# Residuals and half turns moved from GpSimd and VectorE to TensorE, Newton steps to VectorE, and one GpSimd product earlier

### Which function is being tuned?

```python
h = _L0_tok_ref(x, L0_tok_weight, L0_tok_bias)              # convolution, 9 taps
h = h + _L0_attn_ref(_layernorm(h), ...)                    # 8 heads of 16 dimensions
h = h + _L0_ffn_ref(_layernorm(h), ...)                     # one expert of 16 for each sequence
h = h + _L1_attn_ref(_layernorm(h), ...)                    # softmax attention, 8 heads of 64
h = h + _L1_ffn_ref(_layernorm(h), ...)                     # two experts of 8 for each token

def _fourier_attention(...):
    diff = q[:, :, :, None, :] - k[:, :, None, :, :]
    s = jnp.where(near0, R, jnp.sin(R * safe) / safe)
    score = jnp.prod(s, axis=-1)
    a4 = score ** 4
    attn = a4 / (jnp.sum(a4, axis=-1, keepdims=True) + EPS)
```

### Which lines change?

- Rests: TensorE forms in PSUM the argument times the identity less the pieces so far times minus the identity, and ScalarE copies the next piece from there. GpSimd's subtractions and the tile `left` go.
- Half turns: TensorE adds the argument and the half turns times a diagonal of -pi in PSUM; VectorE clips from PSUM.
- Newton step of the norms "in" and "ffn": GpSimd keeps the sum and the power; five small operations go to VectorE.
- GpSimd takes `ratios(i - 1)` ahead of the scaling of the denominator of head i.
- The output projection, the gate and the expert of a batch write to the bank `ATTEND`, no longer to `SIDE`; several places and waits move with that.

```diff
--- before.py
+++ after.py
...
@@ -119,9 +119,10 @@
 
 
         magic_col = sb("magic_col", [P, 2])
+        half_turn = sb("half_turn", [P, P])
+        minus_one = sb("minus_one", [P, P], BF16)
         prep = sb("prep", [P, 8, L])
         arg = [prep[:, 2 * s:2 * s + 2, :] for s in range(2)]
-        left = [prep[:, 4 + 2 * s:6 + 2 * s, :] for s in range(2)]
         turns = sb("turns", [P, 2, L])
         piece = [[sb(f"piece{s}_{p}", [P, 2, L], BF16) for p in range(NPIECE)] for s in range(2)]
 
...
@@ -313,9 +310,9 @@
             sp.wait_ge(op_mask, 16 * 4 * NOP)
             sp.wait_ge(op_one, NOP)
             for b in range(B):
-                for s, p in ((1, 0), (1, 1), (0, 0), (1, 2), (0, 1), (0, 2)):
+                for s, p in ((1, 0), (1, 1), (1, 2), (0, 0), (0, 1), (0, 2)):
                     store_piece(b, s, p)
-                for s, p in ((1, 0), (0, 0), (1, 1), (1, 2), (0, 1), (0, 2)):
+                for s, p in ((1, 0), (1, 1), (1, 2), (0, 0), (0, 1), (0, 2)):
                     sp.wait_ge(piece_out[s][p], 32 * b + 32)
                 for g in range(H):
                     load_operands(b * H + g)
...
@@ -375,17 +372,14 @@
                 nc.gpsimd.tensor_scalar(r, nr, -1.0, None, ALU.mult).then_inc(ln_ready[k], 1)
                 pool.wait_ge(s, n + 7)
 
-            def first_left(b, s):
-
-                pool.wait_ge(piece_made[s][0], b + 1)
-                nc.gpsimd.tensor_tensor(left[s][:, :, :], arg[s][:, :, :], piece[s][0][:, :, :], ALU.subtract).then_inc(left_made[s], 1)
-
-            def third_piece(b, s):
-
-                pool.wait_ge(piece_made[s][1], b + 1)
-                wait(pool, piece_out[s][2], 32 * b)
-                nc.gpsimd.tensor_tensor(piece[s][2][:, :, :], left[s][:, :, :], piece[s][1][:, :, :],
-                                        ALU.subtract).then_inc(piece_made[s][2], 1)
+            def inverse_std(k, b):
+
+                s = ln_step[k]
+                pool.wait_ge(agg_made[k], 2 * b + 2)
+                wait(pool, ln_ready[k], b)
+                nc.gpsimd.tensor_tensor(lnw[k][:, 0, :], agg[k][:, :, 1], eps_col[:, :], ALU.add).then_inc(s, 1)
+                pool.wait_ge(s, 6 * b + 1)
+                nc.gpsimd.tensor_tensor(lnw[k][:, 1, :], lnw[k][:, 0, :], pow_col[:, :], ALU.pow).then_inc(s, 1)
 
             def add_norm(b):
 
...
@@ -395,20 +389,11 @@
 
             def side(u):
                 ahead, step = (u + 4) // UB + 1, (u + 4) % UB
-                if 0 < ahead < B:
-                    if step == 4:
-                        layer_scale("in", ahead)
-                    if step == 11:
-                        first_left(ahead, 1)
-                    if step == 13:
-                        third_piece(ahead, 1)
-                        first_left(ahead, 0)
-                    if step == 15:
-                        third_piece(ahead, 0)
+                if 0 < ahead < B and step == 3:
+                    inverse_std("in", ahead)
                 behind, step = u // UB - 1, u % UB
-                if 0 <= behind < B:
-                    if step == 10:
-                        layer_scale("ffn", behind)
+                if 0 <= behind < B and step == 10:
+                    inverse_std("ffn", behind)
                 if u in (112, 124):
                     layer_scale("at", u // 124)
                 if u in (114, 126):
...
@@ -436,14 +421,14 @@
                 fold(num8, num[j], 2 * L).then_inc(num8_done, 1)
                 side(2 * i + 2)
 
+                if i:
+                    ratios(i - 1)
                 pool.wait_ge(scale_done, i + 1)
                 pool.wait_ge(den8_done, i + 1)
                 nc.gpsimd.tensor_tensor(den8, den8, scale_f, ALU.mult).then_inc(den_scaled, 1)
                 pool.wait_ge(den_scaled, i + 1)
                 fold(den_f[:, :, :], den8, L).then_inc(den_f_done, 1)
                 pool.wait_ge(den_f_done, i + 1)
-                if i:
-                    ratios(i - 1)
                 wait(pool, rec_done, 2 * i)
                 nc.gpsimd.tensor_tensor(den_pair[:, :], den_f[:, 0, :], den_f[:, 1, :], ALU.mult).then_inc(den_pair_done, 1)
                 pool.wait_ge(num8_done, i + 1)
...
@@ -543,13 +525,14 @@
 
                 act.wait_ge(arg_made[s], b + 1)
                 wait(act, piece_out[s][0], 32 * b)
+                wait(act, rest_made[s], 2 * b)
                 nc.scalar.copy(piece[s][0][:, :, :], arg[s][:, :, :]).then_inc(piece_made[s][0], 1)
 
-            def second_piece(b, s):
-
-                act.wait_ge(left_made[s], b + 1)
-                wait(act, piece_out[s][1], 32 * b)
-                nc.scalar.copy(piece[s][1][:, :, :], left[s][:, :, :]).then_inc(piece_made[s][1], 1)
+            def next_piece(b, s, p):
+
+                act.wait_ge(rest_made[s], 2 * b + p)
+                wait(act, piece_out[s][p], 32 * b)
+                nc.scalar.copy(piece[s][p][:, :, :], bank[SIDE].rearrange("p (s t) -> p s t", s=2)).then_inc(piece_made[s][p], 1)
 
             def half_turns(b):
 
...
@@ -586,22 +569,22 @@
                         first_piece(ahead, 1)
                     if at == (11, 1):
                         whole_turns(ahead)
-                    if at == (12, 3):
-                        second_piece(ahead, 1)
-                    if at == (12, 4):
+                    if at in ((11, 3), (12, 3)):
+                        next_piece(ahead, 1, at[0] - 10)
+                    if at == (14, 1):
                         first_piece(ahead, 0)
-                    if at == (14, 1):
-                        second_piece(ahead, 0)
+                    if at in ((15, 1), (15, 4)):
+                        next_piece(ahead, 0, 1 + at[1] // 4)
                 behind, at = u // UB - 1, (u % UB, place)
                 if 0 <= behind < B:
                     if at == (7, 4):
                         keep_turned("o", behind)
-                    if at in ((11, 1), (11, 3)):
+                    if at in ((12, 1), (12, 3)):
                         normalise("ffn", behind, place // 2)
                     if at == (13, 4):
                         keep_turned("ffn", behind)
                 if 1 <= behind <= B:
-                    if at == (0, 3):
+                    if at == (1, 2):
                         gate_exp(behind - 1)
                 if u in (113, 125) and place in (1, 3):
                     normalise("at", u // 125, place // 2)
...
@@ -801,20 +789,36 @@
             def aggregate(k, b, u):
 
                 dve.wait_ge(bst_made[k], 2 * b + u + 1)
-                wait(dve, ln_step[k], 7 * b)
+                if k in ("at", "mo"):
+                    wait(dve, ln_step[k], 7 * b)
                 nc.vector.bn_aggr(agg[k][:, u, :], bst[k][:, u, :]).then_inc(agg_made[k], 1)
 
-            def reduce_args(b):
-
-                dve.wait_ge(whole, b + 1)
-                wait(dve, left_made[0], b)
-                nc.vector.scalar_tensor_tensor(arg[0][:, :, :], turns[:, :, :], -PI, arg[1][:, :, :],
-                                               ALU.mult, ALU.add).then_inc(arg_step, 1)
+            def layer_scale(k, b, part):
+
+                w, m = lnw[k], agg[k][:, :, 0]
+                ve, y, t, t2, nmr, r, t3 = (w[:, i, :] for i in range(7))
+                q, n = ln_step[k], 6 * b
+                if part == 0:
+                    dve.wait_ge(q, n + 2)
+                    wait(dve, nrm_made[k], 2 * b)
+                    nc.vector.tensor_tensor(t, ve, y, ALU.mult).then_inc(q, 1)
+                    dve.wait_ge(q, n + 3)
+                    nc.vector.tensor_tensor(t2, t, y, ALU.mult).then_inc(q, 1)
+                elif part == 1:
+                    dve.wait_ge(q, n + 4)
+                    nc.vector.tensor_scalar(t3, t2, -0.5, 1.5, ALU.mult, ALU.add).then_inc(q, 1)
+                    dve.wait_ge(q, n + 5)
+                    nc.vector.tensor_tensor(r, t3, y, ALU.mult).then_inc(q, 1)
+                else:
+                    dve.wait_ge(q, n + 6)
+                    nc.vector.scalar_tensor_tensor(nmr, m, -1.0, r, ALU.mult, ALU.mult).then_inc(ln_ready[k], 1)
 
             def clip_args(b):
 
-                dve.wait_ge(arg_step, b + 1)
-                nc.vector.tensor_scalar(arg[0][:, :, :], arg[0][:, :, :], HALF_PI, -HALF_PI, ALU.min, ALU.max).then_inc(arg_made[0], 1)
+                dve.wait_ge(args_reduced, b + 1)
+                wait(dve, rest_made[0], 2 * b)
+                nc.vector.tensor_scalar(arg[0][:, :, :], bank[SIDE].rearrange("p (s t) -> p s t", s=2), HALF_PI, -HALF_PI,
+                                        ALU.min, ALU.max).then_inc(arg_made[0], 1)
 
             def divide_o(b, part):
 
...
@@ -835,14 +839,15 @@
 
                 hb = h[:, 2 * b:2 * b + 2, :]
                 dve.wait_ge(proj_done, 2 * b + 2)
-                nc.vector.tensor_tensor(hb, two(late_ps(b)[:, 0:L]), hb, ALU.add).then_inc(attn_added, 1)
+                dve.wait_ge(av_copied, min(b * H + H + 2, NHEAD))
```

(168 more changed lines are left out.)

### What does the profiler show before the change?

The page is one execution under the profiler, slowest core; times in us unless marked ns, Lnnn a source line. Parts: engine busy times, 40 slices in busy tenths (PEclk is TensorE's granted clock), DMA queues, the critical chain, the costliest instruction groups (busy, mean ns, idle before and its releaser), DMA issues.

```text
span 1491.7 us, 17307 instructions
## 1 busy us (share of the span) xinstructions
PE 1072.2 (72%) x4820; PEld 516.8 (35%) x4820; DVE 1209.6 (81%) x1560; ACT 1004.6 (67%) x1499; POOL 1140.9 (76%) x925
## 2 busy tenths in 40 slices
PE   4565766666676667676767676666677699999998
PEld 3112322222232223222322232212222466666666
DVE  0799999989988998899889998998999556564343
ACT  2676777777777777787777777777767566554332
POOL 3399899998998899899989998999979946542000
PEclk9999999999999999999999999999999899999999
DMA  2400000000000000000000000000000000000000
GB/s 69 100 8 25 11 6 20 15 9 7 23 14 8 7 24 12 8 6 21 12 8 12 18 13 6 13 18 9 7 5 1 2 1 3 1 1 1 8 8 15
DMA packets 29077, 20.79 MB, mean 14 GB/s; under 512 B 6572, under 2 KB 25622, under 8 KB 28982
## 3 DMA queue, kind: packets, MB, share of 16 engines
q1 hardware_dynamic: 28406, 19.43, 4.8%
q10 hardware_dynamic: 576, 0.26, 0.1%
HBM read 12.33 MB, written 7.34 MB: 13 GB/s over the span
## 4 chain that ended last, share of the span: by engine, by line
PE 39%; DVE 27%; issue 20%; ACT 7%; POOL 6%; SPq 1%; DVEq 0%; DMA 0%; POOLq 0%; ACTq 0%
DVE num L949 17%; PE pair L1332 11%; DVE rec_pair L963 6%; PE pair L1494 4%; PE pair L1482 4%; PE pair L1344 4%; PE pair L1174 3%; ACT den L647 2%; DVE den L956 2%; PE pair L1304 2%; PE pair L1429 2%; PE pair L1388 2%; PE pair L1402 2%; ACT pair L660 2%; POOL eight L441 1%
## 5 line engine op out<-in xcount | busy, mean ns | idle before, releaser
L1332 PE MATMUL pair<-q_op,k_op 10*128 10x512 bf16 x2048 | 532.5, 603 | 381.7 <-DVE num L949 306.5
L956 DVE SCALAR_TENSOR_TENSOR den<-pair,den 128x1024 f32<-128x1024 f32 x384 | 461.2, 1216 | 59.3 <-PE pair L1332 56.6
L660 ACT ACTIVATE pair<-pair 128x1024 f32<-128x1024 f32 x384 | 381.9, 1006 | 143.2 <-PE pair L1332 142.1
L949 DVE SCALAR_TENSOR_TENSOR num<-pair,num 128x1024 f32<-128x1024 f32 x384 | 443.0, 1198 | 27.0 <-ACT pair L660 27.0
L1332 PEld LDWEIGHTS pair<-q_op,k_op 10*128 10x128 bf16 x2048 | 96.7, 100 | 742.6 <-DVE num L949 422.2
L647 ACT ACTIVATE den<-pair 128x1024 f32<-128x1024 f32 x128 | 131.1, 1024 | 125.0 <-PE pair L1332 125.0
L441 POOL TENSOR_TENSOR eight<-eight 128x1024 f32<-128x1024 f32 x64 | 150.3, 2349 | 68.7 <-ACT eight L666 68.5
L419 POOL TENSOR_TENSOR head<-eight 128x512 f32<-128x512 f32 x128 | 162.9, 1273 | 10.0
L419 POOL TENSOR_TENSOR eight<-den 128x1024 f32<-128x1024 f32 x64 | 150.9, 2358 | 9.4 <-DVE den L956 9.4
L419 POOL TENSOR_TENSOR eight<-num 128x1024 f32<-128x1024 f32 x64 | 154.4, 2412 | 1.8 <-DVE num L949 1.8
L450 POOL TENSOR_TENSOR eight<-eight 128x1024 f32<-128x1024 f32 x64 | 150.7, 2355 | 0.0
(11 more groups left out here) (203 smaller groups left out, 1475.7 us busy)
## 6 DMA issues: line engine op xcount, KB each, us to landing
k_op<-k_pieces SPq DMA_DIRECT2D x256, 12.0 KB
q_op<-q_pieces SPq DMA_DIRECT2D x256, 12.0 KB
q_pieces<-piece SPq DMA_DIRECT2D x48, 64.0 KB, 1.5
k_pieces<-piece SPq DMA_DIRECT2D x48, 64.0 KB, 1.6
xs<-in_x SPq DMA_DIRECT2D x16, 64.0 KB, 2.6
w_sb<-in_w SPq DMA_DIRECT2D x1, 1024.0 KB
out<-h SPq DMA_DIRECT2D x4, 256.0 KB, 2.3
q_op<-in_q_rows SPq DMA_DIRECT2D x16, 40.0 KB
```

The costliest lines, as they stand in the source:

```text
L660: nc.scalar.activation(a[:, :], a[:, :], ACT.Sin).then_inc(act_done[c], 1)
L949: nc.vector.scalar_tensor_tensor(n, pair[PAIR[c]][:, :], scale, n, ALU.mult, ALU.mult).then_inc(taken[c], 1)
L956: nc.vector.scalar_tensor_tensor(d, pair[PAIR[c]][:, :], 1.0, d, ALU.mult, ALU.mult).then_inc(taken[c], 1)
L1332: mm = nc.tensor.matmul(a[:, t * 512:(t + 1) * 512], k_op[j][r:r + ROWS, lane, par * P:(par + 1) * P], q_op[j][r:r + ROWS, :, lane, :], st ...
```

### How long did it take before?

| What | Value |
|---|---|
| Time, median of 3 runs | 1490.39 us (1489.42 to 1491.78) |
| Profiled execution | 1493.49 us, span 1491.7 us |
| Busy TensorE (PE) | 1072.2 us, 72% |
| Busy VectorE (DVE) | 1209.6 us, 81% |
| Busy ScalarE (ACT) | 1004.6 us, 67% |
| Busy GpSimd (POOL) | 1140.9 us, 76% |

### What was expected?

VectorE was taken to set the pace in the 64-head stretch: 1490.4 us less 17 saved there plus 7 of delayed fills gave about 1480 us, 8 times in 10 between 1464 and 1497.

### Did it help?

The edit cost 6.3% of the run time.

The changed kernel takes 1585.59 us (median of 4 runs, 1581.53 to 1587.03) against 1489.91 us: the ratio is 1.0635, 95% interval 1.0613 to 1.0658. It is slower by 95.7 us. The profiled execution took 1581.53 us with a span of 1579.8 us.

What follows compares the result with a forecast made beforehand.

Steps and rivals of the forecast that it cites:

- saves 17 us: VectorE in the heads: net 2.4 us a batch less work, 17 us over seven batches.
- TensorE's new work delays fills by 7 us: Heads: new matmuls in the convolution's chain of waits delay fills, charged 1 us a batch, 7 us in all.
- Ten tiny operations, about 1.6 us a batch: VectorE: ten operations of two Newton steps, priced at an aggregate's 0.16 us each, add about 1.6 us a batch.
- TensorE: about 9 us a batch, of which 1 us is charged: Four float32 matmuls of 256 columns, four of 512, six bfloat16: about 9 us in five slots; 1 us charged for delayed fills.
- the strongest way to the other side: TensorE matmuls ahead of fills delay them 4.5 us a batch against 2.4 saved: about 1505 us; slower overall given 0.22.
- 2.4 us a batch saved on VectorE: VectorE's net saving in the heads: 4.05 us saved less about 1.6 us of tiny Newton operations.
- 4.05 us a batch saved on VectorE: VectorE: half-turn subtraction of 2.29 us removed, clip cut from 2.41 to about 0.65 us by reading PSUM.
- The start and the end as even: Before and after the heads: no gain or loss was counted.
- GpSimd only waited, nothing is counted for its product: GpSimd in the heads waited only for ScalarE's near reciprocal, 18.7 us; the reordered product fills that wait, counted as nothing.

### Why was the prediction wrong?

The forecast was 1480 us, 10 us faster: VectorE sets the pace in the heads and saves 17 us, TensorE's new work delays fills by 7 us. The kernel came to 1585.6 us, 95.7 us slower. **The main cause is work that was added to the engine that sets the pace, or put ahead of what that engine waits for, with prices taken too low: TensorE's rests and half turns cost a net 42.3 us, the Newton steps on VectorE 36.8 us.** With the Newton steps alone put back on GpSimd the kernel took 1548.8 us; with the rests, half turns and clip put back as well, 1506.5 us; the last 14 to 17 us belong to the moves of projection, gate and expert and to GpSimd's earlier product, which stayed in.

- *Ten tiny operations, about 1.6 us a batch.* This step failed. The price of 0.16 us came from an aggregate of moments, which is not held up by GpSimd: it took 0.17 us in the middle of a GpSimd instruction of 2.35 us. A Newton operation took 0.09 to 0.17 us when GpSimd idled. Beside a running GpSimd instruction these sums, products and scalings in SBUF took up to 2.27 us; all 38 of the changed kernel that took more than 0.25 us ended within 0.03 us of the end of such an instruction. In the changed kernel the 80 Newton operations took 54.7 us in sum, 6.8 us a batch. The kernel before already showed it: the subtraction of half turns and the clip, 512 columns in SBUF, took 2.29 and 2.41 us there, a product of 1,024 columns from PSUM 1.2 us. The forecast used this difference for the gain and forgot it for the cost. The Trainium skill, SBUF — State Buffer, section "SBUF: two separate sides", says that a GpSimd instruction and a VectorE operation in a two-port mode, or one with two SBUF inputs if the GpSimd instruction reads SBUF, lock each other out for a whole instruction. The trace agrees with that rule, with 1.44, 2.27 and 2.26 us instead of 0.16 us.
- *TensorE: about 9 us a batch, of which 1 us is charged.* Both numbers failed. A float32 matmul is two instructions in the trace: a call of 512 columns takes 2.0 us and one of 256 about 1.1 us. The forecast took the row of one instruction, 0.71 us, for a whole call. With the Newton steps put back the trace has (64.2 + 19.4 + 17.0) / 8 = 12.6 us a batch in float32 matmuls; the bfloat16 ones took 26.4 / 8 = 3.3 us in the changed kernel, where the forecast's sum left them 1.4 us. That is some 15 us in place of 9. In the slots the cost, net of what VectorE saved, was 3.9 us a batch, where the forecast had charged 1 us and set a saving against it: 148.2 us with the rests and half turns on TensorE, 144.3 us with them put back as well. Cutting about 4.7 us a batch of the matmuls gave back 22.6 us, making the rests twice cost 51.5 us more. In these slots TensorE's time goes into the sum at half its length or more: per batch 148.2 to 145.8 us for 4.7 us less (float32 rests 64.2 to 33.0 us, bfloat16 ones 26.4 to 19.7 us, over eight batches), and 148.2 to 154.8 us for 9.0 us more (64.2 to 116.1 and 26.4 to 46.7 us). The forecast did name this mechanism as the strongest way to the other side: new matmuls push fills back by half their length, 4.5 us a batch. It put 1505 us on it, which was too little, since it set 2.4 us a batch saved on VectorE against it and left out the second instruction of each float32 matmul, the start, the moves and the real price of the Newton steps.
- *4.05 us a batch saved on VectorE.* The size was right against the kernel before, and it bought nothing. The clip from PSUM took 0.68 us and the subtraction is gone. But the slot that held both lasted 12.2 us in the kernel before and 12.0 us in the changed one; with the Newton steps put back it lasted 11.9 us without the two and 11.7 us with them, since a rest of 2.9 us on TensorE now stands in that slot, where VectorE idled 3.02 us for a fill.
- *The start and the end as even.* What follows the heads is within 3 us (324 and 321 us). At the start the first slot ends 8.1 us later, since the rests of the first batch stand in the chain ahead of the first transfer of operands; with the Newton steps back and the rests on TensorE it was 9.8 us later than with both back, which is part of the 42.3 us.
- *The moves of projection, gate and expert* weren't in the sum at all. Together with the earlier product they hold 14.2 us (1506.5 against 1492.2 us). The slots show 2.1 us a batch where both halves of the expert stand in one slot, and 1.3 us in slot 11, the twelfth of a batch (9.26 against 7.94 us), some of which other slots give back; no run tried these by themselves, so the cause of this part stays open.
- *GpSimd only waited, nothing is counted for its product.* This held: with the product back in its place the kernel took 1581.6 us, 4 us less, and the intervals of the two overlap.

The parts are not strictly additive. The Newton steps alone, put into the kernel before, cost 26.6 us, while taking them out of the changed kernel gave 36.8 us. Their durations differ less, 50.4 us in sum against 54.7 us. What differs most is the first slot of a batch, which holds the step of one norm: it grew from 11.11 to 12.72 us in the kernel before, and from 8.61 to 14.08 us in the changed one. In the kernel before this slot also held the gate's exponential, which the change moved one slot on; whether the Newton step hid behind that there was not tried.

### What carries over to other kernels?

Price a tiny operation by a row of its own kind: same engine, same operation, same memory of its operands, same neighbour at work, not by its size. If a row of the old kernel is slow for its size, ask what it waits for before moving more work of that kind to the engine. Work given to an engine that idles a third of the time, as TensorE did here in mid-kernel (188.6 us busy of 280), is free only in slots where that engine isn't the one waited for; count its instructions in the trace (a float32 matmul had two here) and look at what stands behind it in its order.

### What did the runs show of the hardware that was not expected?

TensorE's granted clock seems to be the cause at first sight: 0.615 in the changed kernel's mean, 0.995 before. Busy time of each engine from 500 to 900 us (PE, PEld, DVE, ACT, POOL with their counts, then the granted clock), of the changed kernel:

```profile
500.00:900.00 400.00, 268.49 (x1014) 108.94 (x1013) 347.35 (x367) 277.34 (x349) 312.41 (x193) 0.50 0.04 12
```

of the kernel before:

```profile
500.00:900.00 400.00, 268.30 (x1060) 108.26 (x1060) 368.70 (x380) 299.81 (x377) 365.01 (x263) 1.00 0.05 13
```

and of the one with the second rests cut:

```profile
500.00:900.00 400.00, 282.07 (x1094) 118.47 (x1092) 349.88 (x364) 292.07 (x368) 337.71 (x237) 1.00 0.04 12
```

But a fill took the same in every kernel: the median is 603 ns in all of them, whether the column says 0.50 or 1.00. The convolution at the start tells the levels apart. TensorE of the kernel before, and then of the changed kernel, in order of time:

```profile
26.58 2.80 PE L1174 MATMUL pair<-conv_w_sb,xs 128*128 128x128 f32 x10 [1.13 <-ACT v_ext L539]
```

```profile
39.41 1.54 PE L1176 MATMUL pair<-conv_w_sb,xs 128*128 128x128 f32 x10 [0.77 <-ACT piece L535]
```

Ten matmuls take 2.80 us in one and 1.54 us in the other, and the column says 1.00 for both. The first record of a clock change is at 1181 us in the trace of the kernel before and at 31 us in that of the changed kernel; ahead of its first record the column has nothing to show but 1.00. By the durations, both kernels run nearly all of the heads at the lower level (0.50, 1.2 of 2.4 GHz), so the clock does not make the difference in the heads. In the changed kernel the clock stood at the upper level when those ten matmuls ran, after TensorE had been at work with short pauses from 20 us on, and fell at 45 us, when it stood idle for 4.39 us before its first fill.
